# An earlier place for one group of row maxima, and three zero products, in a two-layer attention kernel

**Trace summary.** The page is one execution under the profiler, slowest core; times in us unless marked ns, Lnnn a source line. Parts: engine busy times, 40 slices in busy tenths (PEclk is TensorE's granted clock), DMA queues, the critical chain, the costliest instruction groups (busy, mean ns, idle before and its releaser), DMA issues.

```text
span 271.8 us, 6171 instructions
## 1 busy us (share of the span) xinstructions
PE 254.2 (94%) x2453; PEld 176.3 (65%) x2453; DVE 184.8 (68%) x511; ACT 142.8 (53%) x260; POOL 79.4 (29%) x130
## 2 busy tenths in 40 slices
PE   7986799989998999999999999999879899999995
PEld 2644356657655755775675566566546588999995
DVE  2488225777696534676787889789965747977482
ACT  2241345545554454556777677777777475234150
POOL 3324801093779332303233330432200110200000
PEclk9998599999999999999999999999999999999999
DMA  6993007004100000000000000000000000101011
GB/s 195 349 331 92 0 11 301 4 0 121 40 0 2 1 2 2 0 2 0 2 0 2 1 2 0 4 0 2 2 0 4 0 2 0 40 1 41 0 39 46
DMA packets 8205, 11.16 MB, mean 41 GB/s; under 512 B 1512, under 2 KB 7024, under 8 KB 8048
## 3 DMA queue, kind: packets, MB, share of 16 engines
q1 hardware_dynamic: 7472, 10.67, 12.0%
q10 hardware_dynamic: 704, 0.08, 0.2%
HBM read 9.69 MB, written 1.06 MB: 40 GB/s over the span
## 4 chain that ended last, share of the span: by engine, by line
PE 78%; DVE 12%; issue 3%; DMA 2%; ACT 2%; SPq 1%; POOL 1%; DVEq 0%
PE ps L993 10%; PE ps L1076 10%; PE ps L1094 9%; PE ps L1214 9%; PE ps L1200 7%; PE ps L1042 6%; PE ps L999 5%; PE ps L1124 5%; DVE stack L725 4%; PE ps L1066 4%; PE ps L1101 4%; PE ps L1055 3%; PE ps L1024 3%; DMA vaug<-in_hide_k_d 2%; PE ps L969 2%
## 5 line engine op out<-in xcount | busy, mean ns | idle before, releaser
L725 DVE TENSOR_REDUCE stack<-ps 128x2 f32<-128x324 f32 (+1 forms) x128 | 67.5, 586 | 33.6 <-PE ps L1042 33.5
L507 ACT ACTIVATE prob<-ps 128x768 f32<-128x768 f32 (+1 forms) x64 | 55.3, 915 | 32.4 <-PE ps L1076 32.4
L1076 PE MATMUL ps<-q,qk 32*128 32x256 f32 (+1 forms) x512 | 34.1, 381 | 0.1
L1094 PE MATMUL ps<-prob,vaug 128*32 128x256 f32 (+1 forms) x512 | 31.5, 364 | 1.5 <-issue 0.5
L1076 PEld LDWEIGHTS ps<-q,qk 32*128 32x128 f32 x512 | 23.8, 189 | 11.1 <-issue 10.1
L341 POOL TENSOR_SCALAR var_eps<-mv 128x2 f32<-128x2 f32 x12 | 2.7, 222 | 95.0 <-DVE mv L661 95.0
L564 ACT ACTIVATE prob<-ps,bfc_sb 128x256 f32<-128x256 f32 x32 | 14.6, 478 | 23.9 <-PE ps L1200 23.6
L993 PE MATMUL ps<-wqkv_sb,hT 128*128 128x512 f32 (+1 forms) x64 | 23.0, 492 | 0.0
L1094 PEld LDWEIGHTS ps<-prob,vaug 128*32 128x32 f32 x512 | 14.0, 110 | 13.0 <-issue 6.0
L501 ACT ACTIVATE q<-ps 128x256 f32<-128x256 f32 x32 | 12.2, 383 | 17.0 <-PE ps L1055 16.8
L512 ACT ACTIVATE oT_raw<-ps 128x256 f32<-128x256 f32 x32 | 12.3, 384 | 13.1 <-PE ps L1094 13.1
(11 more groups left out here) (123 smaller groups left out, 507.2 us busy)
## 6 DMA issues: line engine op xcount, KB each, us to landing
w_ada_sb<-in_w_ada1T SPq DMA_DIRECT2D x1, 1536.0 KB, 9.0
w_ada_sb<-in_wfc1T SPq DMA_DIRECT2D x1, 1024.0 KB, 5.3
gamma<-gamma_dram SPq DMA_DIRECT2D x1, 1024.0 KB, 6.9
w_ada_sb<-in_wfc2T SPq DMA_DIRECT2D x1, 1024.0 KB, 5.6
wqkv_sb<-in_wqkvT SPq DMA_DIRECT2D x2, 384.0 KB, 9.2
out<-xs SPq DMA_DIRECT2D x3, 256.0 KB, 2.1
xs<-in_x SPq DMA_DIRECT2D x2, 256.0 KB, 3.6
w_ada_sb<-in_w_adaT SPq DMA_DIRECT2D x1, 512.0 KB, 4.1
```

The source lines that it names most:

```text
L507: nc.scalar.activation(prob[:, g % 2, 2 * a:2 * a + 2, 0:cols], ps[:, bank:bank + 2, 0:cols], ACT.Exp, scale=scale).then_inc(exp_done, 1)
L725: nc.vector.tensor_reduce(stack[:, k % 2, :, GROUP * g + 2 * a + j, D], ps[:, bank_of(*use) + j, 0:cols].rearrange("p (t k) -> p t k", t=N ...
L1076: last = mm(ps[:, bank, col:col + T - q0], qk[slot(j), key_at(k, g), kt * P:(kt + 1) * P], q2[slot(j), g % 2, q0:T], start=not opened, sto ...
L1094: last = mm(ps[slot(j), OB, q0:T], vaug[L][:, k % 2, kt, j if L == 0 else GROUP * g + j, :], prob[:, g % 2, j, kt * T:kt * T + T - q0], st ...
```

**Timings so far.**

| what | before |
|---|---|
| time of three runs, median | 273.83 us (271.86 to 273.94) |
| the profiled execution's own time, and its span | 274.07 us, 271.8 us |
| TensorE busy | 254.2 us, 94% of the span |
| VectorE, ScalarE, GpSimd busy | 184.8, 142.8, 79.4 us |
| mean granted clock of TensorE, whole span | 0.979 |
| granted clock, 27 to 38 us | 0.63 |
| granted clock, 38 to 60 us, and 60 to 272 us | 1.00, 1.00 |
| four zero products (L936) at 9.55 us | 1.04 us |
| ScalarE's exponential of `sm_l` (L578) at 23.77 us | 0.22 us |
| TensorE groups L1066, L1076, L1024, L1042, L1055, L1094, L1066 that start from 24.68 to 33.53 us, summed | 1.17 + 1.67 + 1.24 + 1.35 + 0.69 + 1.51 + 1.46 = 9.09 us |
| the same kinds of group that start from 38.20 to 42.16 us | 0.81 + 0.94 + 0.71 + 0.78 + 0.38 + 0.86 + 0.81 = 5.29 us |

**Task.**

```python
h = (x - mu) * jax.lax.rsqrt(var + LN_EPS)
h = h * (1.0 + scale[:, None, :]) + shift[:, None, :]
q = (h @ Wq.T).reshape(B, T, N_HEADS, HEAD_DIM).transpose(0, 2, 1, 3)
c_kv = h @ Wkd.T
...
scores = jnp.einsum('bhtd,bhsd->bhts', q, k_exp) / jnp.sqrt(jnp.asarray(HEAD_DIM, x.dtype))
scores = jnp.where(mask[None, None], jnp.asarray(-jnp.inf, x.dtype), scores)
attn = jax.nn.softmax(scores, axis=-1)
y = jnp.einsum('bhts,bhsd->bhtd', attn, v_exp)
out = y.transpose(0, 2, 1, 3).reshape(B, T, C) @ Wo.T
return x + out
```

**Change tried.** VectorE takes the two maxima of group 1 of unit 0 ahead of the wait for the rest of x, the statistics of batch 2 and the step that makes `sm_l`. TensorE makes three zero products between the scores of group 1 and the first transposition of shifted queries, after it has waited for the three uses of the bank `OB`, as that transposition does too.

```diff
             for a in range(2):
                 maxima(0, 0, a)
             prepare(1, 1)
+            for a in range(2):
+                maxima(0, 1, a)
             dve.wait_ge(x_rest_in, 16)
             norm_stats(2)
             dve.wait_ge(scale_in, 16)
             nc.vector.tensor_scalar(sm_l[:], scale_sb[:], 4.605170185988092, None, ALU.min).then_inc(sm_min, 1)
-            for a in range(2):
-                maxima(0, 1, a)
             norm_apply(2)
...
-            def keep_running(products):
-
+            def keep_running(products, after=0):
+
+                if after > 0:
+                    pe.wait_ge(ob_taken, after)
                 for _ in range(products):
                     mm(ps[:, OB, :].rearrange("p (a k) -> p a k", k=P), still[:],
                        still[:].unsqueeze(1).to_broadcast([P, GROUP, P]), start=True, stop=True)
...
             scores(0, 1, True, banks)
+            keep_running(3, len(OI))
             shifted_queries(0, 0)
```

**Effect.** Change in run time: -1.1%.

| | before | after |
|---|---|---|
| median | 274.74 us (271.86 to 279.15, 20 runs) | 271.86 us (269.26 to 273.90, 20 runs) |
| ratio to before | | 0.9892 (95% interval 0.9859 to 0.9924) |
| profiled execution: time, span | 274.07 us, 271.8 us | 272.12 us, 269.8 us |
| mean granted clock, profiled execution | 0.979 | 0.987 |
| granted clock, 25 to 35 us | 0.50 | 1.00 |

The kernel is faster by 1.1%, with an interval from 0.8 to 1.4%. The ratio leaves out runs that lie over 1.5% above the fastest run of the same kernel, while medians and ranges are of all runs.

What follows compares the result with a forecast made beforehand. It took TensorE's 2.08 us idle wait and the half clock after it as the cost, with TensorE 94% busy afterwards. -1.0 - 3.8 + 0.3 = -4.5 us gave 269.3 us; allowing for later waits, 269.6 us, range 268.0 to 273.2.

Steps and rivals of the forecast that it cites:

- TensorE's clock: Groups between 24.68 and 35 us: the clock holds, so 9.09 us at half clock cost 5.29 us, 3.8 us less.
- The earlier start of the maxima: Shifted scores after group 1: maxima go first, so the scores open at about 23.7 us, 1.0 us less.
- The new wait for `sm_l`: ScalarE's first exponentials wait for `sm_l` until about 25.8 us; TensorE's wait grows from 1.0 to 1.3 us: 0.3 us more.
- The products: Three zero products in TensorE's idle time before the shifted scores: about 0.8 us added, some 0.3 us left idle.
- The rival: The new 1.3 us wait at 25.4 us itself lowers the clock, giving 273.3 us; no chance of its own stated.
- the carry to the end: From the changed stretch to the kernel's end: TensorE, 94% busy, carries the 4.5 us gain, less a few tenths.

**Why the prediction was right, and where it was off.**

The forecast was 269.6 us, in a range of 268.0 to 273.2 us, with faster by over 1% as the likeliest case. The measured median is 271.86 us against 274.74 us, a ratio of 0.9892. The range and the direction held, the likeliest time was 2.3 us too low. "Faster by over 1%" came true by a hair: it is 1.1%, in an interval from 0.8 to 1.4%.

**The main cause is TensorE's clock.** Before, TensorE stood idle for 2.08 us, from 22.6 to 24.7 us, while VectorE made statistics and two maxima; right after that the granted clock fell from 1.00 to 0.50 (1.2 GHz) and stayed there from 25.0 to 35.2 us, although TensorE was busy for 8.49 of the 10 us from 25 to 35. With eight zero products in the wait and the maxima where they were, no useful work started earlier, the clock stayed at 1.00, and the stretch from the scores of group 1 to the modulation products fell from 14.83 to 10.98 us: 3.85 us for the clock alone, where 3.8 was forecast. Three products alone gave the same 10.98 us. As whole kernels both were faster than before, with ratios of 0.992 (0.9874 to 0.9967) and 0.9923 (0.9877 to 0.9968).

**The earlier start of the maxima** was forecast to give 1.0 us, less 0.3 us for a new wait. Together the two gave 0.91 us: the stretch is 10.07 us with the move, 10.98 without. The whole stretch became 4.76 us shorter, where the sum said 4.5.

**The new wait for `sm_l`** was taken as 0.3 us and is 0.1 us: it is ScalarE's wait for the operand of its exponential, now made behind the maxima. TensorE's wait ahead of the next scores is 1.09 us, and 0.99 us, as before, in a kernel in which VectorE made `sm_l` ahead of the moved maxima. The prediction had ScalarE free to start 0.7 us ahead of `sm_l`, as if the first pair of banks were done well before the second. But both pairs finish in the last four products of the group, so the exponentials cannot start before its end.

**The products were not needed.** They were counted as part of what holds the clock. With the move alone the wait is 1.07 us, the clock stays at 1.00, and the stretch is 10.07 us, the same as with them; in 16 runs no mean clock is under 0.984. The rival, that a second wait of over a microsecond would lower the clock and give back the gain, is not what the profiles show: with the move alone, waits of 1.07 and 1.09 us stood 1.7 us apart and the clock held. (It was priced at 273.3 us without a working; the forecast's own terms without the clock's 3.8 us give 273.1 us.) It is not ruled out for every run: 6 of the 32 runs of the whole change have a mean clock of 0.981 or 0.982, at 273.7 to 274.1 us, and a long stretch at half clock would give that as well as several short ones (0.983 was profiled once, in the kernel with eight products: two short stretches and a fall behind the last product). None of the six was profiled.

**The step that failed is the carry to the end:** that TensorE, 94% busy, would bring the 4.5 us there "less a few tenths for later waits". The busy share was right and the waits hardly changed. In the two profiled executions what ate the gain is the clock at other places. In that of after it fell to 0.50 for about 3.4 us twice, from 9 us, with which 1.34 us went, and from 80.7 us, with which 1.38 us went, which leaves 2.04 us of 4.76 at TensorE's last product. Neither is work that the change makes or takes away: the first lies ahead of all that it touches, the second behind a wait of 1.03 us that the kernel before has too, at 84.2 us, with the clock at 1.00. They come in some executions and not in others. The forecast put one profiled execution of before, which happened to have neither, beside an imagined one of after at full clock throughout. The usual execution of before is slower than that one: its mean clock is about 0.975 against 0.979. By an estimate from the 3.4 us of a short stretch, which take 0.006 off the mean, that fits one such stretch besides the long one. So the short stretches are hardly a price of the change, and with 12 runs of the whole change beside 23 of before on one chip the medians were 3.7 us apart.

The mean granted clock of each run tells how often. The long stretch takes 0.019 off it. Of 48 runs of before, 41 lie under 0.984, with a median of 275.6 us, and 2 lie over 0.996, at 269.9 and 272.1 us: even the old order of work kept the clock now and then. Of 32 runs of the whole change, 6 lie under 0.984, at a median of 274.0 us, 19 from 0.984 to 0.996, and 7 above, at a median of 269.3 us. That last figure is what was forecast for a clock that holds; it is the best seven runs of 32, not the middle one. The changed kernel is thus rid of the stretch of 10 us in at least 26 of 32 runs, and keeps the short ones.

A second source of spread is not the clock. Of the 12 runs of the whole change with a mean clock from 0.992 to 0.994, 8 took 270.5 to 271.0 us and 4 took 272.8 to 273.0 us. One of the 4 was profiled: it has one short stretch, and from TensorE's last product to the end of the span it needs 5.5 us, where the other profile of the same kernel needs 3.4 us. The forecast has no such term, and the cause is open.

The Trainium skill ("TensorE: Matmul & The Clock Gate", section "What's actually happening") says that the window of the monitor that sets this clock runs freely and is not reset by the start of a kernel, so that the point of a change depends on where the work falls in it. The runs here fit that, though they do not show the monitor: in profiles of kernels that are alike up to 21 us the first short stretch starts at 9.0, 9.9, 10.0, 10.5 or 10.7 us or not at all. The page's table has two states, full and half rate; the windows here show 1.00 and 0.50 and, where one holds a change, a mean of the two.

**What to carry to other kernels.**

An idle stretch of TensorE can cost more in what follows it than in itself: here 2.08 us of waiting was followed by 10.2 us at half clock, and 3.85 us came back when 0.8 us of the wait was filled with zeros, but moving the operation that was waited for did that and 0.9 us more. So move the work first, and keep the filler only if a run without it is worse. Where runs of one kernel spread by several microseconds, read the gain of a local change between two points that both traces pass, and the clock of every run beside its time; a single profile of before shows one draw of the clock, not the usual one.

**What the runs showed of the hardware that was not expected.**

- The clock did not come back soon once the work was dense again. From 25.0 to 35.2 us it stayed at 0.50 with 8.49 of the 10 us from 25 to 35 busy and one wait of 0.99 us inside, and the short stretches lasted 3.4 us, also with TensorE busy nearly throughout.
- One wait of 1.03 us (L1057, L1055 before) was followed by half clock in the profile of after and by full clock in that of before; the wait of 0.62 us ahead of it and the work between them are alike in both.
- The time behind the issue of the last store differed by 2.2 us between two executions of one kernel in which that store was issued 0.02 us apart.
